# A graph network kernel: the fourth network's weighted sum as a dense fp32 product, its weights scattered by GpSimd beside earlier stages

## The diff under test

The weights of the fourth network's edges (times equal pairs' sums) are written as fp32 values into a second matrix, `shares`, in device memory. ScalarE's queue fills it with zeros from a blank area in 50 slices of 3.3 MB, spread over the stages between the building and the second network; `ZEROS_AT` says how many slices after which block. VectorE sums the weights of equal pairs near each edge, 8 instructions a group, 40, 36 and 28 groups in the third layer of the first network, in the second and in the third network (`WEIGH_AT`); for each group two rows of keys and of weights are loaded to all partitions. GpSimd scatters the 104 groups, 8 times 128 elements of four bytes each, and must be through before the gathers of the maximum. The weighted sum is then 1000 fp32 matmuls over 100 panels of 1.6 MB, three buffers deep, whose row operand stays in the chip's memory; the gathers, the selection matrices and the separate multiplication by the inverse degree of this stage are gone. In the maximum, the selection matrix of a group is built by one instruction instead of eight. In set-up, the inputs that are not needed at once are loaded after the first keys, a zeroed piece is announced as soon as it is written, the number of pieces that a group of scatters needs is computed exactly, and TensorE no longer waits for all inputs.

```diff
+ZPARTS = 5
+ZEROS_AT = {"built": 5, "dense1": (1, 2) * 5, "taken1": 5, "dense2": (1, 0) * 5, "taken2": 10,
+            "dense3": (1, 0) * 5, "taken3": 5}
+WEIGH_AT = {2: (0,) + (5,) * 8 + (0,), 3: (4,) * 9 + (0,), 4: (6,) * 4 + (4,) + (0,) * 5}
...
+        shares = nc.dram_tensor("shares", [NBLK + 1, CPIECE], F32).ap()
+        shares_flat = shares.rearrange("c (e o) -> (c e) o", o=1)
+        blank = nc.dram_tensor("blank", [128, 6400], F32).ap()
+        share_rows = nc.dram_tensor("share_rows", [1, EP + 256], F32).ap()
...
+        slices, known_blank = [0], [0]
+
+        def blank_slices(act, n):
+
+            while known_blank[0] < slices[0] // ZPARTS:
+                act.wait_ge(blanked[known_blank[0]], 16 * ZPARTS)
+                act.sem_inc(shares_blank, 1)
+                known_blank[0] += 1
+            for _ in range(n):
+                c, q = divmod(slices[0], ZPARTS)
+                act.dma_start(piece(shares, c)[:, q * 6400:(q + 1) * 6400], blank).then_inc(blanked[c], 16)
+                slices[0] += 1
+
...
+        def share_loads(act, n):
+
+            for g in range(loads_begun[0], loads_begun[0] + n):
+                b = g % 2
+                if g > 1:
+                    act.wait_ge(kw_used, g - 1)
+                for row, to in ((key_rows[g:g + 1, 1:1 + KRS], KW[b][0]),
+                                (share_rows[0:1, g * GE + 1:g * GE + 1 + KRS], KW[b][1])):
+                    act.dma_start(to, bass.AP(row.tensor, row.offset, [[1, 128], [1, KRS]])).then_inc(kw_in[b], 16)
+            loads_begun[0] += n
+
...
+        def act_dense(act, n):
+
+            for c in range(NBLK):
+                keep_dense(act, n, c // 2, c % 2, False)
+                if n == 2 and c == 0:
+                    act.wait_ge(unit_rows, 1)
+                    act.dma_start(share_rows[0:1, 128:128 + EP].rearrange("o (g e) -> (o g) e", g=G),
+                                  unit_w).then_inc(share_rows_out, 16)
+                blank_slices(act, ZEROS_AT[f"dense{n}"][c])
+                if n == 2:
+                    if c == 1:
+                        act.wait_ge(share_rows_out, 16 * 3)
+                    share_loads(act, WEIGH_AT[2][c])
             act.wait_ge(dense_taken, NBLK * (n + 1) + 2)
-            if also is not None:
-                act.wait_ge(also, 1)
+            if n == 2:
+                act.wait_ge(kw_used, shares_read((2,)))
             act.sem_inc(lin_src, NBLK)
+            blank_slices(act, ZEROS_AT[f"taken{n}"])
 
         def zero_piece(act, c):
...
-            for c in range(1, NBLK):
-                if c >= 2:
-                    act.wait_ge(zero_out[c % 2], 16 * (c // 2))
-                    act.sem_inc(zeroed, 1)
-                zero_piece(act, c)
-            for b in range(2):
-                act.wait_ge(zero_out[b], 16 * (NBLK // 2))
+            for c in range(NBLK):
+                act.wait_ge(zero_out[c % 2], 16 * (c // 2 + 1))
                 act.sem_inc(zeroed, 1)
+                if c + 1 < NBLK:
+                    zero_piece(act, c + 1)
 
         def act_build(act):
...
+            sp.wait_ge(key_out, 16)
+            for b in range(2):
+                keys_in(0, b)
+            late_loads()
+            sp.dma_start(blank.rearrange("p (m f) -> p m f", m=8),
+                         SSB[:, 0:800].unsqueeze(1).to_broadcast([128, 8, 800])).then_inc(blank_out, 16)
+            for at in (0, EP + 128):
+                sp.dma_start(share_rows[0:1, at:at + 128], SSB[0:1, 0:128]).then_inc(share_rows_out, 16)
...
+        def pool_shares(pool):
+
+            need = pool.value_load(zneed_i[0:1, 0:1], min_val=1, max_val=NBLK)
+            for g in range(G):
+                pool.wait_ge(share_ready, g + 1)
+                pool.wait_ge(shares_blank, need)
+                need = pool.value_load(zneed_i[0:1, min(g + 1, G - 1):min(g + 1, G - 1) + 1], min_val=1, max_val=NBLK)
+                for t in range(g * GT, (g + 1) * GT):
+                    nc.gpsimd.indirect_dma_start(
+                        out=shares_flat, out_offset=bass.IndirectOffsetOnAxis(ap=share_at[:, t:t + 1], axis=0),
+                        in_=share[:, t:t + 1], in_offset=None).then_inc(shares_out, 16)
 
...
+        def dve_shares(dve, n):
+
+            for g in range(shares_begun[0], shares_begun[0] + n):
+                b = g % 2
+                dve.wait_ge(kw_in[b], 32 * (g // 2 + 1))
+                for k in range(GT):
+                    t = g * GT + k
+                    last = nc.vector.scalar_tensor_tensor(
+                        out=share_junk[k], in0=KW[b][0][:, k * 128:k * 128 + NEAR], scalar=share_key[:, t:t + 1],
+                        in1=KW[b][1][:, k * 128:k * 128 + NEAR], op0=ALU.is_equal, op1=ALU.mult,
+                        accum_out=share[:, t:t + 1])
+                last.then_inc(kw_used, 1)
+                dve.wait_ge(kw_used, g + 1)
+                dve.sem_inc(share_ready, 1)
+            shares_begun[0] += n
+
...
+            share_keys(dve, 2)
+            for c in range(NBLK):
+                dve_shares(dve, WEIGH_AT[4][c])
+                dve.wait_ge(panel_used, NPAN + NBLK * NSUB * 4 + (c + 1) * NSUB)
+                degree_mean(dve, c)
             dve.wait_ge(lin_src, 4 * NBLK)
...
+        def dve_weighted(dve):
+
+            for c in range(NBLK):
+                dve.wait_ge(wpanel_used, (c + 1) * NSUB)
+                degree_mean(dve, c)
+            dve.wait_ge(lin_src, 6 * NBLK)
+
+        def pe_weighted(pe):
+
+            rows_written(pe, 7)
+            for c in range(NBLK):
+                pe.wait_ge(lin_src, 5 * NBLK - 1 + c)
+                for p in range(NSUB):
+                    u = c * NSUB + p
+                    pe.wait_ge(wpanel_in[u % NWP], 16 * (u // NWP + 1))
+                    for j in range(SUBJ):
+                        for h, (lo, w) in enumerate(((0, HALF), (HALF, BLK - HALF))):
+                            last = nc.tensor.matmul(dense_ps[c % 2][h], h_rows[0:TN, p * SUBJ + j, :],
+                                                    wpanel[u % NWP][0:TN, j, lo:lo + w],
+                                                    start=(p == 0 and j == 0), stop=(p == NSUB - 1 and j == SUBJ - 1))
+                    last.then_inc(wpanel_used, 1)
+
         def act_scales(act):
...
+            placed_after(dve, nc.vector.scalar_tensor_tensor(out=keyloc[:, 0:T], in0=keyloc[:, 0:T], scalar=1.0,
+                                                             in1=is_end[:, :], op0=ALU.add, op1=ALU.mult))
+            placed_after(dve, nc.vector.tensor_scalar(keyloc[:, 0:T], keyloc[:, 0:T], 1.0, None, ALU.subtract))
...
+        def load_wpanel(sp, u):
+
+            c, p = divmod(u, NSUB)
+            sp.dma_start(wpanel[u % NWP].rearrange("p j d -> p (j d)"),
+                         piece(shares, c)[:, p * SUBJ * CJ:(p + 1) * SUBJ * CJ]).then_inc(wpanel_in[u % NWP], 16)
+
...
+            def late_loads():
+                for dst, src in ((AA[:, :], a["x_rows"]), (src_i[:, :], a["src_t"]), (ew[:, :], a["ew_t"]),
+                                 (weights[:, :, :], a["weights"]), (vectors[:, :], a["vectors"]),
+                                 (X[:, :], a["x_t"])):
+                    sp.dma_start(dst, src).then_inc(loaded, 16)
+                sp.dma_start(start_penalty, row_pen).then_inc(pen_out, 16)
+                sp.dma_start(table[N:NR, :].rearrange("(p r) f -> p (r f)", p=75),
+                             SSB[0:75, 0:2 * D]).then_inc(pen_out, 16)
...
             with pool.If(flag[pool] == 0):
+                pool_shares(pool)
                 pool.wait_ge(xp_ready, NBLK)
...
-            link(dve, nc.vector.tensor_scalar(zneed_f, PS[0:1, 512 + G:512 + 2 * G], 1.0 / BLK, 1.5, ALU.mult, ALU.add))
-            link(dve, nc.vector.tensor_scalar(zneed_i[:, :], zneed_f, float(NBLK), None, ALU.min))
+            link(dve, nc.vector.tensor_copy(zneed_f, PS[0:1, 512 + G:512 + 2 * G]))
+            link(dve, nc.vector.tensor_tensor(
+                out=beyond, in0=zneed_f.unsqueeze(2).to_broadcast([1, G, NBLK]),
+                in1=limits[:, :].unsqueeze(1).to_broadcast([1, G, NBLK]), op=ALU.is_ge))
+            link(dve, nc.vector.tensor_reduce(out=zneed_f, in_=beyond, axis=AX.X, op=ALU.add))
...
-            pe.wait_ge(loaded, 16 * 6)
...
-            either(pe, lambda: pe_sum(pe, 1), lambda: pe_general(pe, 6))
-            pe_linear(pe, 11, [("L3_W2_self", B), ("L3_W2_neigh", A)], after_src=(lin_src, 5 * NBLK))
```

More of the change, by code:

```diff
@@ L213, in build_program @@
         near_in = sem("near_in")
+        blank_out = sem("blank_out")
+        blanked = [sem(f"blanked{c}") for c in range(NBLK)]
+        shares_blank = sem("shares_blank")
+        share_rows_out = sem("share_rows_out")
+        kw_in = [sem(f"kw_in{b}") for b in range(2)]
+        kw_used = sem("kw_used")
+        share_ready = sem("share_ready")
+        shares_out = sem("shares_out")
+        wpanel_in = [sem(f"wpanel_in{u}") for u in range(NWP)]
```

(109 more changed lines are left out.)

83 lines of the change are left out of this document (59 added, 24 removed).

## The computation

```python
wsum = segment_sum(edge_weight_raw, dst, num_segments=N)
w = edge_weight_raw / maximum(wsum, EPS)[dst]
feat = relu(x @ W_pool + b_pool)
neigh = segment_max(feat[src] * w[:, None], dst, num_segments=N)
rst = x @ W1_self + neigh @ W1_neigh + b1
h = relu(rst / maximum(norm(rst, axis=1, keepdims=True), EPS))
neigh2 = segment_sum(h[src] * w[:, None], dst, num_segments=N) / maximum(deg, 1.0)[:, None]
out = relu(h @ W2_self + neigh2 @ W2_neigh + b2)
```

## The kernel as it stood

| | |
|---|---|
| time, median of 3 (lowest, highest) | 7561.13 us (7559.76, 7568.33) |
| profiled execution, and its span | 7555.98 us, span 7554.3 us |
| granted TensorE clock, mean | 0.734 |
| busy: PE, DVE, ACT, POOL | 3957.4, 2144.7, 613.8, 3260.9 us |
| gathers, line 291 (1664) | 1582.5 us |
| count scatters, line 491 (832) | 811.5 us |
| turned scatters, line 500 (832) | 864.8 us |
| matmuls of the dense products, line 365 (15000) | 3010.3 us |
| matmuls of the weighted sum, line 312 (1664) | 386.3 us |

### Profiler output for the unedited kernel

How to read it: one execution, slowest core, us unless ns; L and a number is a source line. 1 busy time by engine, 2 the same in 40 slices (tenths; PEclk the granted TensorE clock), 3 DMA queues, 4 the chain that set the end, 5 groups by cost and what they waited for, 6 DMA issues and landing times. The chain is left out here.

```text
span 7554.3 us, 73954 instructions
## 1 busy us (share of the span) xinstructions
PE 3957.4 (52%) x23572; PEld 2902.6 (38%) x23572; DVE 2144.7 (28%) x6010; ACT 613.8 (8%) x1373; POOL 3260.9 (43%) x3340
## 2 busy tenths in 40 slices
PE   0144444311111679969959979856555663333333
PEld 0022222200000357647637657545555553323233
DVE  5433333000000058840160030224333433222223
ACT  0000000000000020010100000123222220000000
POOL 3666666677777200000000000056666644666663
PEclk9966666655555789979969979877777776656555
DMA  9844554200000236546326446323333321111111
GB/s 388 332 159 160 172 167 131 44 5 9 9 5 9 80 110 200 167 130 200 127 92 199 161 140 203 122 86 91 87 87 89 92 67 50 45 47 46 46 46 43
DMA packets 308083, 838.75 MB, mean 111 GB/s; under 512 B 92925, under 2 KB 143000, under 8 KB 307720
## 3 DMA queue, kind: packets, MB, share of 16 engines
q1 hardware_dynamic: 166440, 563.85, 22.5%
q0 software_dynamic: 106496, 109.69, 6.3%
q10 hardware_dynamic: 35040, 163.85, 6.1%
HBM read 646.22 MB, written 190.90 MB: 111 GB/s over the span
## 5 line engine op out<-in xcount | busy, mean ns | idle before, releaser
L291 POOL DMA_INDIRECT PAN<-table,src_i x1664 | 1582.5, 951 | 3374.1 <-DMA table<-ST 2548.9
L365 PE MATMUL PS<-PAN,HH 125*128 125x375 bf16 (+1 forms) x10000 | 1877.9, 306 | 1110.2 <-issue 1073.3
L365 PEld LDWEIGHTS PS<-PAN,HH 125*128 125x128 bf16 x10000 | 987.1, 99 | 1601.7 <-issue 1213.9
L365 PE MATMUL PS<-PAN,XP 125*128 125x375 bf16 (+1 forms) x5000 | 1132.4, 305 | 363.2 <-issue 363.1
L491 POOL DMA_INDIRECT counts<-val_slot,idx_slot x832 | 811.5, 975 | 521.4 <-issue 273.3
L500 POOL DMA_INDIRECT turned<-firsts,src_f x832 | 864.8, 1039 | 312.0 <-issue 312.0
L312 PE MATMUL PS<-PAN 128*128 128x128 f32 x1664 | 386.3, 426 | 804.2 <-DMA PAN<-table,src_i 804.2
L365 PEld LDWEIGHTS PS<-PAN,XP 125*128 125x128 bf16 x5000 | 493.9, 99 | 618.6 <-issue 439.4
L312 PEld LDWEIGHTS PS<-PAN 128*128 128x128 f32 x1664 | 360.4, 329 | 830.2 <-issue 810.8
L1010 DVE BATCH_NORM_STATS2 stats<-BB x120 | 50.7, 475 | 1780.5 <-ACT BB L945 1779.8
L775 PE MATMUL PS<-PAN,BB 128*128 128x128 f32 x1664 | 359.1, 403 | 254.1 <-ACT BB L804 216.7
(11 more groups left out here) (209 smaller groups left out, 2618.5 us busy)
## 6 DMA issues: line engine op xcount, KB each, us to landing
PAN<-counts SPq DMA_DIRECT2D x300, 800.0 KB
counts<-SSB ACTq DMA_DIRECT2D x10, 8000.0 KB
turned<-SSB SPq DMA_DIRECT2D x50, 1600.0 KB
PAN<-counts ACTq DMA_DIRECT2D x100, 800.0 KB
PAN<-turned SPq DMA_DIRECT2D x100, 800.0 KB
BB<-key_rows SPq DMA_DIRECT2D x104, 575.5 KB
BB<-start_penalty SPq DMA_DIRECT2D x104, 512.0 KB
PAN<-table,src_i POOLq DMA_INDIRECT x1664
```

Of the source, the lines that this page charges most:

```text
L291: nc.gpsimd.indirect_dma_start(out=gbuf[g % 2][:, k, :], out_offset=None, in_=source, in_offset=bass.IndirectOffsetOnAxis(ap=src_i[:, t:t ...
L365: last = nc.tensor.matmul(dense_ps[b][h], xpart[part][0:TN, s * SUBJ + j, :], panel[u % NPAN][0:TN, j, lo:lo + w], start=(s == 0 and j == ...
```

## Timing with the edit

Change in run time: +3.6%.

The changed kernel takes 7826.15 us (median of 8 runs, 7818.09 to 7860.04), the kernel before 7564.86 us (8 runs): a ratio of 1.0355, 95% interval 1.0336 to 1.0374. It is 3.5% slower. Its profiled execution spans 7832.4 us.

A forecast was written before the change was run, and what follows sets the result against it. The fourth network's weighted sum was taken as bound by GpSimd's gathers and the chain behind them. Terms: 7561 - 620 (weighted sum) - 45 (set-up) + 810 (scatters) + 15 (contention) = 7721; predicted 7720 us, 8 in 10 between 7150 and 7920.

The forecast's parts named there:

- The weighted sum: Fourth network's weighted sum: 500 pairs of fp32 matmuls replace GpSimd's gathers, about 575 us instead of 1195.9, saving about 620 us.
- The hold: Stages 3 to 5: 832 four-byte scatters hold TensorE's issue, 7.5 to 8 us a group, adding about 810 us.
- Set-up: Set-up, where GpSimd waits 89 us for zeroed pieces: smaller first requirement and late loads give back about 45 us.
- Contention: Contention with 164 MB of zeros and the doubled key loads adds 15 us.
- half the hold: Scatters beside the later products: half the charge of about 810 us for holding TensorE's issue gives 7315 us.

## Afterwards

### Why the prediction was right, and where two of its terms were wrong

**The outcome.** The forecast was slower, 7720 us in a range from 7150 to 7920 us; measured were 7826.15 us against 7564.86 us before. The main cause is that GpSimd's 832 indirect scatters, put beside three dense products in which GpSimd had been idle (the third of the first network, the turned one of the second and the one of the third), hold back the issue of TensorE's matmuls: the same kernel without them took 6953.87 us, so they cost 872 us, more than the 658 us that the new weighted sum gives.

**The weighted sum (said: 620 us less).** The step was right and a little small: the wait across the stage fell from 1195.90 to 537.77 us, 658 us. The estimate of 575 us for the new product had 545 us of matmuls at the full clock and 30 us for waits and a cool start; the whole wait is shorter than the first of these terms, so the 30 us were not spent. In the stretch from 7400 to 7500 us the product ran at the granted clock of 1.00, the 2.4 GHz level, and its panels did not bind it: they came at 312 GB/s while TensorE was busy for 100.00 of 100 us.

**The hold (said: 810 us more).** This carried the forecast. It was read from the kernel before, where TensorE issued 71 matmuls in 200 us beside back-to-back scatters and 716 in 100 us after them. The stages in question lie in another part of the program, with four-byte elements instead of two, and nothing in the trace of before showed those together; that the hold carries over was a judgement, and the runs bear it out. The charge of 810 us, 7.5 to 8 us for each of the 104 groups of eight scatters, was too small by about 8%: measured are 872 / 104 = 8.4 us. As was expected, TensorE runs freely at the head of a burst, in the third product for 10 to 11 us behind a long pause of GpSimd; then it is held till the burst's end and some 3 to 7 us on.

**What holds.** The forecast spoke of scatters only, and experiments narrowed that down. Gathers of four bytes in their place took 7790.13 us, gathers of whole 512-byte rows 7795.55 us, scatters of 16 elements instead of 128 7855.77 us: all within 36 us of the 7826 us (these are single runs). With a tile zeroed by GpSimd in place of each scatter, 0.8 us each, the kernel took 6948.04 us, as without any. So neither the write to device memory, nor the size of an element, nor their number matters, and GpSimd's being busy does not either: an indirect transfer that GpSimd issues does. Whether a plain one would is not shown. The Trainium skill, "Perfetto Trace Analysis", section "DMA Instruction — SWDGE (GPSIMD)", says that what the profile records of such an instruction ends when the descriptors have been generated, not when the data have moved. The traces agree with this: a gather of 128 rows of 512 bytes is recorded with 956 ns and one of 128 elements of four bytes with 958 ns, so the recorded time does not follow the bytes.

**Set-up (said: 45 us less).** This step failed. It took GpSimd's earlier first scatter for time won by the whole kernel. GpSimd did start 36.7 us earlier (55.39 against 92.05 us), but the first product ended 7.7 us later: its last block is taken at 2691.43 us in the kernel before and at 2699.08 us after, and 3.6 us of that are left at the first block of the second product. The gain shrank on GpSimd itself: its last scatter of the first matrix starts only 18.8 us earlier (1316.0 against 1334.8 us), and the first of the turned scatters 14.6 us earlier (1360.2 against 1374.8 us). And the turned scatters, which write the turned copy of the matrix, nearly stop TensorE while it works on the first product. ScalarE takes each of the ten blocks of that product when TensorE has finished it. When the turned scatters began, it had taken six blocks before, the last at 1367.39 us, and five after, the last at 1319.65 us. Within the hold one more block was finished in either kernel, and part of another:

```profile
2203.18 0.48 ACT L393 ACTIVATE DEG<-PS 128x375 f32 x1
2576.04 0.48 ACT L393 ACTIVATE DEG<-PS 128x375 f32 x1 [371.46 <-PE PS L380]
```

```profile
1520.05 0.48 ACT L404 ACTIVATE DEG<-PS 128x375 f32 x1 [198.99 <-remote]
2530.04 0.48 ACT L404 ACTIVATE DEG<-PS 128x375 f32 x1
```

The first fence is the kernel before, the second the changed one (ScalarE's timeline). The last turned scatter starts at 2511.5 and at 2497.4 us. Behind it the kernel before had three blocks to take, from 2576.04 us on, the changed one four, from 2530.04 us on; the 14 us that the hold ended earlier went into the block that was still to do.

Two things left that block over. Up to the start of its own turned scatters, the trace of the kernel before has 2567 matmuls, that of the changed one 2395, 172 fewer. Of these, 110 are what the kernel before issued from 1360.2 to 1374.8 us: an earlier start of the engine that does the holding moved the hold forward over TensorE's work. The other 62 were missing already at 1360.2 us, for TensorE itself began later. ScalarE's queue, which writes the zeroed pieces before it loads panels, loaded the first panel at 364.07 instead of 330.86 us, and TensorE's first matmul of the product started at 370.68 instead of 337.82 us:

```profile
337.82 1.22 PE L365 MATMUL PS<-PAN,HH 125*128 125x375 bf16 x4 [311.42 <-issue]
...
370.68 1.23 PE L376 MATMUL PS<-PAN,HH 125*128 125x375 bf16 x4 [344.89 <-issue]
```

All this is read from the two traces; the set-up was not undone alone.

**Contention (said: 15 us more).** This term was too small. Without the scatters, the kernel still lost 58 us net between the start of the second product and the weighted sum. There are three large losses. In the second product it is 28 us: every second block is computed beside two slices of zeros of 3.3 MB and takes 48 instead of 41 us. Another 30 us lie at the end of the turned product, where five slices go out at once and TensorE waits for its panels (the changed kernel's timeline):

```profile
4978.56 0.90 PE L376 MATMUL PS<-PAN,HH 125*128 125x375 bf16 x4 [4.47 <-DMA PAN<-turned]
4989.79 1.20 PE L376 MATMUL PS<-PAN,HH 125*128 125x375 bf16 x4 [5.38 <-DMA PAN<-turned]
5001.30 1.23 PE L376 MATMUL PS<-PAN,HH 125*128 125x375 bf16 x4 [5.99 <-DMA PAN<-turned]
```

And 19 us lie between the third product and the first block of the turned one, which the forecast did not reckon with. Most of it comes of the order of ScalarE's work and not of bandwidth. ScalarE waits for the last weighing of VectorE and then starts ten slices of zeros, which takes it 10.87 us, before it takes up the next step, 20.3 us after the last block instead of 2.5 us (timeline of the kernel without the scatters):

```profile
3745.57 0.75 ACT L405 ACTIVATE AA<-PS 128x375 f32<-128x375 f32 x2 [41.24 <-PE PS L391]
3754.71 10.87 ACTq L418 DMA_DIRECT2D shares<-blank  x10
3765.86 1.46 ACT L1036 ACTIVATE BB<-PS,vectors 128x625 f32 x2 [19.54 <-issue]
```

Other steps on the way are quicker by about 20 us together, for reasons that were not looked into.

**The sum as measured.** 7554 (span before) + 4 (set-up) - 658 (weighted sum) + 872 (hold) + 58 (contention) = 7830; the profiled span is 7832. Against the forecast the hold came out 62 us larger, set-up 49 us and contention 43 us worse, and the weighted sum 38 us better. The misses are small beside the range, which left room for half the hold.

**What stays open.** Through what the transfers reach TensorE and VectorE is not settled. Counting the records of matmuls and weight loads from the start of a burst of transfers to TensorE's first gap, there are 76 + 73 = 149 in 10.1 us in one burst of the changed kernel, 71 + 70 = 141 in 9.8 us in another, 88 + 86 = 174 in 11.7 us at the start of the turned scatters before. In a changed kernel with part of the third product written as a short loop for TensorE there are only 61 + 59 = 120 in 8.5 us. In such bursts the count and the time go together, so they do not tell one from the other. In the weighted sum of the kernel before, GpSimd issued 24 gathers in a row in 30.1 us and TensorE was not held, having issued only 39 + 37 = 76 in that time. That fits a stock of instructions handed to an engine in advance, whose supply the transfers hold up, and which pauses of GpSimd refill. It is a reading of counts and not shown. The kernel with that loop (three of the five row tiles of each panel in 6 matmuls repeated three times) took 7843.65 us, and the loop was held like the rest, which speaks against one simple form of it.

The trace speaks against another form, that the transfers hold up the packets that bring in TensorE's program. The profile has two instruction queues, 8 and 14. These are their rows in the changed kernel, first from 2497 to 2700 us, behind the turned scatters, then from 3420 to 4088 us, the third product with all its bursts (a queue without a packet has no row):

```profile
q8 instruction: 13, 0.21, 0.5%
...
q14 instruction: 10, 0.08, 0.0%
```

In the third product TensorE is held with no packet of queue 8 in the trace at all; without the scatters there are none from 3425 to 3746 us either, at the full rate. That queue 8 is the one of TensorE is inferred from its packets, which come while TensorE runs freely through the first product. If so, the held program was in place already, and a shorter loop could not have helped.

The Trainium skill, "SBUF — State Buffer", section "Who interferes with whom", states as its single rule that only the port pair shared by VectorE and GpSimd causes contention for the chip's memory. The run in which GpSimd zeroed a tile beside the products agrees with it: TensorE was not held (6948.04 us). By the rule alone the bursts of transfers would cost TensorE nothing either; measured are 872 us, so this hold is not a contention of that kind.

### What to carry to other kernels

Idle time of GpSimd is not free room for indirect transfers: beside a stage that is bound by TensorE's issue, each group of eight cost 8.4 us of TensorE's time, where GpSimd takes about 10 us to issue it. Better places, as far as the weighted sum of the kernel before shows, are stages in which TensorE issues few instructions. In any place, count what they cost by the rate of matmuls in a stretch that already has them, and expect no gain from starting such an engine earlier unless what it holds has been done. It also pays to run such a change once with the transfers left out, though its results are wrong then: here that kernel took 6953.87 us, 8% less than the one before, and so told what hiding the transfers could win at most, and that they cost 872 us.

### What the runs showed of the hardware that was not expected

- The hold does not depend on direction, element size or number: 7855.77 us with 16 elements, 7790.13 us with four-byte gathers, 7795.55 us with rows, 6948.04 us with GpSimd's own writes.
- Beside the bf16 products it sets in 7 to 12 us after GpSimd begins to issue without a pause, mostly in steps of 0.7 us (1.4, 2.1 and 2.8 us between the starts of matmuls). It reaches VectorE too: in the burst shown above, its weighing instructions start 1.5 and 2.1 us apart instead of 0.4 us, about 20 us in.
- The granted clock falls with the held matmuls, to 0.65 in the densest 100 us and to 0.50 (the 1.2 GHz level) beside the turned scatters; so a held stretch is also slower in the matmuls that it does issue. Over the whole kernel the matmuls of the dense products are busy 168 us longer with the scatters than without them, beside 695 us more of idle time.
- GpSimd needs nearly the same time to issue an indirect transfer whatever it moves: 972 ns for a scatter of 128 elements, 853 ns for one of 16, 958 ns for a gather of 128 elements and 956 ns for a gather of 128 rows of 512 bytes.
